# Layer 1 attention: weighted sum by halves of a quarter, a third score slot, low parts shared with GpSimd

### What does this kernel compute?

```python
# x: (4, 128, 64, 64) float32. Layer 0 (group norm, attention over 4096 positions) comes first; layer 1:
xf = x.reshape(b, c, n)                                  # n = 4096
theta = einsum('oc,bcn->bon', theta_w, xf) + theta_b     # 64 channels
phi   = einsum('oc,bcn->bon', phi_w, xf) + phi_b
g     = einsum('oc,bcn->bon', g_w, xf) + g_b
scores = einsum('bci,bcj->bij', theta, phi)              # 4096 x 4096 for each of 4 images
attention = softmax(scores, axis=-1)
out = einsum('bci,bij->bcj', g, attention)
out = einsum('oc,bcn->bon', W_w, out) + W_b
return x + out.reshape(b, c, h, w)
```

### What does the change do?

In each quarter, tile 0 stays whole, tiles 1, 2 and 3 are split (12 of a group's 16 in place of 8). The low parts of tiles 1 and 2 are computed by GpSimd ("P" in KIND), that of tile 3 by VectorE ("D"). The sum of a quarter is made as two halves of 512 columns, one in each bank of pair 1, and each half is added to acc by itself; pair 0 becomes a third score slot. The ring of split tiles grows from 4 to 6. GpSimd weights g for all tiles of a quarter with a few wide instructions in place of many narrow ones; the copy of a chunk of x into x_stage goes by a DMA in place of GpSimd. The orders of all engines are new.

```diff
--- before.py
+++ after.py
@@ -45,25 +45,78 @@
 W_STEP = NM - MT + 4
 PT_RING = 4
 PV_LAG = 2
-WHOLE = (0, 1)
-SPLIT = (2, 3)
+KIND = ('WPPD', 'WPPD', 'WPPD', 'WPPD')
 HALVES = (slice(0, 2), slice(2, 4))
-NW, NS = len(WHOLE), len(SPLIT)
-HL_RING = 4
-
-
-
...
-PE_ORDER = ("SPSPPSSP", "PTSPSPPSS", "PSPSPSPS", "PGSPSSPSP")
-
-
-ACT_ORDER = ("H2 H3 E0 E1 H6 E2 E3".split(), "H3 T0 E0 E1 H6 E2 E3".split(), "H3 E0 E1 H6 E2 E3".split(),
-             "H3 E0 E1 D0 E2 E3 D1".split())
-
-
-DVE_ORDER = ("M0 L2 M1 L3 M2 M3".split(), "L2 T0 M0 L3 M1 A0 M2 M3".split(), "L2 M0 L3 M1 A1 M2 M3".split(),
-             "L2 G0 M0 L3 M1 D0 M2 A2 R0 M3 W0 D1 A3 R1 W1".split())
...
+FIRST_SPLIT = [k.count("W") for k in KIND]
...
+PE_ORDER = ('SSPPPPPPPSSP', 'PPTPSPSPPPSPS', 'PPPPSPPSPSPS', 'PSPPGSPPSSPPP')
+
+USE_SEQ = []
+for quarter in PE_ORDER:
+    for token in quarter:
+        if token in "STG":
+            USE_SEQ.append({"T": "theta", "G": "g"}.get(token, sum(isinstance(u, int) for u in USE_SEQ)))
+assert len(USE_SEQ) == NQ * NT + 2
+
+
+ACT_ORDER = ('H5 H6 E0 E1 H7 E2 E3'.split(),
+             'H5 T0 H6 E0 E1 H7 E2 E3'.split(),
+             'H5 H6 H7 E0 E1 E2 E3'.split(),
+             'H5 H6 H7 E0 E1 D0 E2 E3 D1'.split())
+
+
+
+DVE_ORDER = ('M0 M1 A0 M2 M3'.split(),
+             'A1 L3 M0 T0 A2 M1 M2 M3 L7'.split(),
+             'A3 M0 M1 A4 M2 M3'.split(),
+             'L3 A5 M0 M1 G0 D0 A6 L7 M2 M3 D1 R0 W0 R1 W1 A7'.split())
+
+
+
+POOL_ORDER = ('G1 L5'.split(),
+             'L2 G2 L5 L6'.split(),
+             'G3'.split(),
+             'L1 L2 L5 L6 T0 G4'.split())
...
+        spare = o + 2 * N
+        assert spare + 3 * QW <= 4 * L + 2 * N + PT_RING * 2 * N
+        homes = [2 * L + i * QW for i in range(2 * NQ)] + [spare + i * QW for i in range(3)]
+        extra = sb("split_extra", [P, QW], F32R)
+        homes = [r[:, a:a + QW] for a in homes] + [extra[:, :]]
+        hlh, hll = [homes[2 * i] for i in range(HL_RING)], [homes[2 * i + 1] for i in range(HL_RING)]
...
+        def home_1(uses, b, what, first):
+
+            if first:
+                if isinstance(what, int) and what >= NT and what % 2:
+                    k, i = divmod((what - NT) // 2, 2)
+                    return pair_home(b, i, len(IN_PAIR[i]) + k)
+                return slot_home(uses, first_use_1(what))
+            k, i = divmod(USE_SEQ.index(what), 3)
+            if i < 2:
+                return slot_home(uses, PER_G1 + U_G1 + 2 * k + i)
+            before = uses.in_third() + k
+            return Home(pair[0], s_pair_full[0], before + 1, s_pair_free[0], before, before + 1)
...
+            def x_chunks(b):
+
+                sp.wait_ge(s_x1, b * NG + NG)
+                sp.dma_start(xs[:, :], xr[:, 0:N]).then_inc(s_xs, 16)
+                with sp.Fori(0, NG - 1) as g:
+                    sp.wait_ge(s_w1[1], Groups(sp, b, g, NG)(1, 1))
+                    sp.dma_start(xs[:, :], xr[:, bass.ds(g * N + N, N)]).then_inc(s_xs, 16)
...
-                def pv(n):
-                    q, t = n // NT, n % NT
-                    a = pair[q % 2]
+                    ins.then_inc(home.s_full, 1)
+
+                def pv(q, h, t):
+                    n = q * NT + t
+                    a, c = pair[1][:, h * N:(h + 1) * N], slice(h * N, (h + 1) * N)
                     if t == 0:
-                        pe.wait_ge(s_acc[q % 2], gi(2, CREDIT + q // 2))
-                    if t in WHOLE:
-                        i = WHOLE.index(t)
-                        pe.wait_ge(s_gw, gi(NQ * NW, q * NW + i + 1))
-                        for c in range(2):
-                            ins = mm(a[:, c * N:(c + 1) * N], gwh[q % 2][:, i, :],
-                                     f[:, q, t, c * N:(c + 1) * N], start=(t == 0), stop=False)
-                        ins.then_inc(s_pvf, 1)
+                        pe.wait_ge(s_acc[h], gi(NQ, ADDED + q))
+                    if not is_split(n):
+                        if h == 0:
+                            pe.wait_ge(s_gw, gi(NQ, q + 1))
+                        ins = mm(a, gwh[q % 2][:, t, :], f[:, q, t, c], start=(t == 0), stop=False)
+                        if h == 1:
+                            ins.then_inc(s_pvf, 1)
                     else:
-                        i = SPLIT.index(t)
-                        m = q * NS + i
-                        pe.wait_ge(s_g, gi(NQ * NS, m + 1))
-                        pe.wait_ge(s_lo1, gi(NQ * NS, m + 1))
-                        for part in (hlh, hll):
-                            for c in range(2):
-                                ins = mm(a[:, c * N:(c + 1) * N], ghl[q % 2][:, i, :],
-                                         part[m % HL_RING][:, c * N:(c + 1) * N],
-                                         start=False, stop=(t == NT - 1 and part is hll))
-                        ins.then_inc(s_pvs[m % HL_RING], 1)
+                        m = split_at(n)
+                        if h == 0:
+                            pe.wait_ge(s_g, gi(NQ, q + 1))
+                            pe.wait_ge(s_lo1[kind_at(n)], gi(N_BY[kind_at(n)], low_at(n) + 1))
+                        mm(a, ghl[q % 2][:, t, :], hlh[m % HL_RING][:, c], start=False, stop=False)
+                        ins = mm(a, ghl[q % 2][:, t, :], hll[m % HL_RING][:, c], start=False, stop=(t == NT - 1))
+                        if h == 1:
+                            ins.then_inc(s_pvs[m % HL_RING], 1)
+                        elif t == NT - 1:
+                            ins.then_inc(s_half, 1)
...
-                def add_sum(q):
-                    m = q * NS + NS - 1
-                    dve.wait_ge(s_pvs[m % HL_RING], gi(NQ * NS // HL_RING, CREDIT + m // HL_RING + 1))
-                    dve.wait_ge(s_acc[q % 2], gi(2, CREDIT + q // 2))
-                    dve.tensor_tensor(acc[:, q * QW:(q + 1) * QW], pair[q % 2][:, :], acc[:, q * QW:(q + 1) * QW],
-                                      ALU.add).then_inc(s_acc[q % 2], 1)
+                def add_sum(q, h):
+                    m = split_at((q + 1) * NT) - 1
+                    if h == 0:
+                        dve.wait_ge(s_half, gi(NQ, q + 1))
+                    else:
+                        dve.wait_ge(s_pvs[m % HL_RING], gi(N_SPLIT // HL_RING, CREDIT + m // HL_RING + 1))
+                    dve.wait_ge(s_acc[h], gi(NQ, ADDED + q))
+                    cols = acc[:, q * QW + h * N:q * QW + (h + 1) * N]
+                    dve.tensor_tensor(cols, pair[1][:, h * N:(h + 1) * N], cols, ALU.add).then_inc(s_acc[h], 1)
 
                 def lo(n):
                     q, t = n // NT, n % NT
-                    m = q * NS + SPLIT.index(t)
-                    dve.wait_ge(s_hi1, gi(NQ * NS, m + 1))
+                    m = split_at(n)
+                    dve.wait_ge(s_hi1, gi(N_SPLIT, m + 1))
                     dve.tensor_tensor(hll[m % HL_RING], f[:, q % NQ, t, :], hlh[m % HL_RING].bitcast(F32),
-                                      ALU.subtract).then_inc(s_lo1, 1)
+                                      ALU.subtract).then_inc(s_lo1["D"], 1)
...
+                def g_weights(k):
+
+                    q = k % NQ
+                    if k == NQ:
+                        for half in range(2):
+                            pool.wait_ge(s_w1[half], gi(1, 2))
+                    pool.wait_ge(s_acc[1], gi(NQ, ADDED + k - 1))
+                    pool.wait_ge(s_g, gi(NQ, k))
+                    c = slice(0, FIRST_SPLIT[q])
+                    pool.tensor_tensor(gwh[q % 2][:, c, 0:CI], rows[:, c, :],
+                                       wgt1[:, q, c].unsqueeze(2).broadcast_to([P, c.stop, CI]),
+                                       ALU.mult).then_inc(s_gw, 1)
+                    c = slice(FIRST_SPLIT[q], NT)
+                    hi_half, lo_half = ghl[q % 2][:, c, 0:CI], ghl[q % 2][:, c, CI:P]
+                    pool.tensor_tensor(part[:, c, :], rows[:, c, :],
+                                       wgt1[:, q, c].unsqueeze(2).broadcast_to([P, NT - c.start, CI]),
+                                       ALU.mult).then_inc(s_gt, 1)
+                    pool.wait_ge(s_gt, gi(NQ, k + 1))
+                    pool_copy(hi_half, part[:, c, :],
+                              zeros[:, 0:CI].unsqueeze(1).broadcast_to([P, NT - c.start, CI])).then_inc(s_gh, 1)
+                    pool.wait_ge(s_gh, gi(NQ, k + 1))
+                    pool.tensor_tensor(lo_half, part[:, c, :], hi_half.bitcast(F32), ALU.subtract).then_inc(s_g, 1)
+
+                def lo(n):
+
+                    q, t = n // NT, n % NT
+                    m = split_at(n)
+                    pool.wait_ge(s_hi1, gi(N_SPLIT, m + 1))
+                    pool.tensor_tensor(hll[m % HL_RING], f[:, q % NQ, t, :], hlh[m % HL_RING].bitcast(F32),
+                                       ALU.subtract).then_inc(s_lo1["P"], 1)
```

More of the change, by code:

```diff
@@ L47, with split_at, whole_at, low_at @@
 PV_LAG = 2
-WHOLE = (0, 1)
-SPLIT = (2, 3)
+KIND = ('WPPD', 'WPPD', 'WPPD', 'WPPD')
 HALVES = (slice(0, 2), slice(2, 4))
```

(63 more changed lines are left out.)

141 lines of the change are left out of this document (59 added, 82 removed).

### What does the profiler show before the change?

The page is one execution under the profiler, slowest core; times in us unless marked ns, Lnnn a source line. Parts: engine busy times, 40 slices in busy tenths (PEclk is TensorE's granted clock), DMA queues, the critical chain, the costliest instruction groups (busy, mean ns, idle before and its releaser), DMA issues.

```text
span 3543.4 us, 49211 instructions
## 1 busy us (share of the span) xinstructions
PE 3384.2 (96%) x15368; PEld 2459.7 (69%) x15368; DVE 2703.9 (76%) x3409; ACT 2258.3 (64%) x3785; POOL 873.8 (25%) x1365
## 2 busy tenths in 40 slices
PE   6999999999899999999989999999998999998998
PEld 5878785555678887556568878756556788875665
DVE  6767767888677767888867667779886677668888
ACT  4666666666466666666546666666655666666664
POOL 1121213333111121333302112233330212124333
PEclk9999999999999999999999999999999999999999
DMA  1000000000100000000010000000001000000001
GB/s 54 0 0 0 0 1 1 0 0 23 49 0 0 0 0 1 1 0 0 30 43 0 0 0 0 1 1 0 0 36 37 0 0 0 0 1 1 0 0 48
DMA packets 8634, 28.83 MB, mean 8 GB/s; under 512 B 2786, under 2 KB 3426, under 8 KB 8034
## 3 DMA queue, kind: packets, MB, share of 16 engines
q1 hardware_dynamic: 7296, 27.53, 2.1%
q10 hardware_dynamic: 1250, 0.23, 0.0%
HBM read 19.37 MB, written 8.39 MB: 8 GB/s over the span
## 4 chain that ended last, share of the span: by engine, by line
PE 78%; DVE 11%; issue 7%; ACT 3%; POOL 1%; DVEq 0%; SPq 0%; ACTq 0%; DMA 0%; POOLq 0%
PE score_slot L394 20%; PE bank_pair L413 13%; PE bank_pair L545 8%; PE score_slot L485 7%; PE bank_pair L423 7%; PE bank_pair L425 7%; PE bank_pair L424 7%; DVE st L873 5%; PE bank_pair L555 3%; DVE acc L938 2%; DVE operands_r L945 1%; PE score_slot L441 1%; ACT work L666 1%; PE score_slot L589 1%; PE score_slot L524 1%
## 5 line engine op out<-in xcount | busy, mean ns | idle before, releaser
L882 DVE TENSOR_TENSOR operands_r<-bank_pair,operands_r 128x512 fp32r<-128x512 f32 x1024 | 706.8, 691 | 542.9 <-ACT operands_r L676 539.2
L676 ACT ACTIVATE operands_r<-bank_pair 128x512 fp32r<-128x512 f32 x1024 | 612.2, 598 | 601.9 <-PE bank_pair L413 595.5
L394 PE MATMUL score_slot<-operands_r 128*128 128x512 f32 x3072 | 841.3, 409 | 9.8 <-ACT work L655 9.2
L666 ACT ACTIVATE work<-score_slot,st 128x1024 f32<-128x1024 f32 x488 | 544.4, 1115 | 407.4 <-DVE st L873 399.3
L485 PE MATMUL score_slot<-operands_r 128*128 128x512 f32 x1952 | 621.9, 441 | 42.0 <-ACT work L666 33.9
L873 DVE TENSOR_REDUCE st<-score_slot 128x1 f32<-128x1024 f32 x488 | 596.1, 1221 | 82.3 <-PE score_slot L485 73.3
L413 PE MATMUL bank_pair<-ident,work 128*128 128x128 f32 x4096 | 616.5, 273 | 2.2
L912 DVE TENSOR_REDUCE st<-score_slot 128x1 f32<-128x1024 f32 x496 | 606.0, 1222 | 14.0 <-PE score_slot L394 7.2
L394 PEld LDWEIGHTS score_slot<-operands_r 128*128 128x128 f32 x3072 | 540.7, 189 | 108.7 <-ACT work L655 10.0
L413 PEld LDWEIGHTS bank_pair<-ident,work 128*128 128x128 f32 x4096 | 504.6, 140 | 155.9 <-DVE operands_r L882 30.1
L655 ACT ACTIVATE work<-score_slot,st 128x1024 f32<-128x1024 f32 x512 | 569.3, 1112 | 32.9 <-DVE st L912 23.8
(11 more groups left out here) (145 smaller groups left out, 2992.6 us busy)
## 6 DMA issues: line engine op xcount, KB each, us to landing
work<-in_x SPq DMA_DIRECT2D x20, 512.0 KB, 5.8
x_residual<-in_x SPq DMA_DIRECT2D x4, 2048.0 KB, 7.8
out<-x_residual SPq DMA_DIRECT2D x16, 512.0 KB, 3.4
wk_sb<-wk_t ACTq DMA_DIRECT2D x1, 64.0 KB
wo_sb<-wo_t ACTq DMA_DIRECT2D x1, 64.0 KB
wq_sb<-wq_t SPq DMA_DIRECT2D x1, 64.0 KB
wv_sb<-wv SPq DMA_DIRECT2D x1, 64.0 KB
wth_sb<-theta_w_t ACTq DMA_DIRECT2D x1, 32.0 KB
```

Of the source, the lines that this page charges most:

```text
L394: ins = mm(s[:, c * N:(c + 1) * N], a[:, t * P:(t + 1) * P], kk[:, q * QW + c * N:q * QW + (c + 1) * N], start=first, stop=last)
L666: act.activation(f[:, q, t, :], home.bank[:, :], ACT.Exp, bias=nm1[:, q, t:t + 1], accum_out=z1[:, q, t:t + 1]).then_inc(home.s_free, 1)
L676: act.activation(pth[n % PT_RING], t_bank[n % 2], ACT.Copy).then_inc(s_hi, 1)
L882: dve.tensor_tensor(ptl[n % PT_RING], t_bank[n % 2], pth[n % PT_RING].bitcast(F32), ALU.subtract).then_inc(s_lo[n % 2], 1)
```

### What were the times without the change?

| what | value |
|---|---|
| measured time, three runs | 3541.59, 3545.38, 3546.19 us |
| span of the profiled execution | 3543.4 us |
| busy in it | PE 3384.2 (96%), DVE 2703.9 (76%), ACT 2258.3 (64%), POOL 873.8 (25%) |
| chain that ended last | PE 78%, DVE 11%, issue 7%, ACT 3%, POOL 1% |
| one steady group of layer 1 | 41.4 us (the same piece of the chain of waits starts at 711.94 and 753.34) |
| whole-tile matmuls (L545) | 485.1 us busy in the span |
| split-tile matmuls (L555) | 280.9 us busy |
| VectorE add or subtract with a PSUM operand | 128x512: 691 ns (L882); 128x1024: 1212 ns (L938, the add to acc) |

### What was predicted before the run?

TensorE was to stay the fullest engine at 36.5 us per steady group; with about 2 us of waits the period was 38.5, 2.9 less, so over 32 groups 3545 - 93 = 3452 us, range 3385 to 3530.

### Faster or slower?

The edit cost 1.7% of the run time.

| kernel | median us | runs | ratio to before, 95% interval |
|---|---|---|---|
| before | 3543.49 | 4 | |
| changed | 3604.05 | 4 | 1.0166 [1.0154, 1.0179] |

What follows compares the result with a forecast made beforehand.

Steps and rivals of the forecast that it cites:

- The work terms: Steady group of layer 1: TensorE loses 3.2 us to 36.5, VectorE comes to 34 to 36, ScalarE 32.3, GpSimd some 30.
- With about 2 us of waits, as now, the period ends near 38.5 us: Steady group of layer 1: TensorE's 36.5 us plus unchanged waits gives a period 2.9 us shorter, 93 us over 32 groups.
- It fits, if its order holds nobody up: GpSimd per group: eight low parts of 2.38 us, 19 us, with its other work some 30 us, fit within the period.
- 1 us of delay for each of VectorE's four large subtracts: The four remaining subtracts per group meet GpSimd instructions of 2.4 us: 4 us in all, of which half shows.
- The other side: GpSimd's late low parts delay exponentials, VectorE's subtracts queue: each group loses 1.5 us, 3593 us; chance of slower 0.14.
- The third slot lets scores run ahead: Score slots in layer 1's groups: a third slot lets scores run ahead; no separate size given.

### Why was the prediction wrong?

The forecast was 3452 us, 93 us faster; the kernel took 3604 us, 60 us slower than before.

**The main cause.** At the end of each group TensorE runs dry: it waits for the chain from the last row maxima over exponentials, row sums and reciprocals to GpSimd's weighted g, and the clock falls to half behind the pauses. With the wait for the weights alone taken away (quarter 0 of the next group weighted with ones, all work kept) the kernel took 3489.9 us, 114 us less than the changed kernel and 54 less than before. In the first 17 us from the product that makes g, TensorE idled 1.3 us before the change, 4.2 us after it, and 2.6 us with the wait gone; in the rest of the group it idled 0.6 to 0.8 us in all three.

**In a steady group** (from one product that makes g to the next; of the seven such intervals in an image the last six, 24 in all) the parts follow so: 38.74 us without the wait; 41.25 with the wait, but with the clock held up by extra matmuls, which may cost something themselves; 42.67 in the changed kernel, with the wait and the low clock. Before the change it was 41.37. So the wait used up what the change had saved, and the low clock behind it made the group slower than before. The gains of the single runs overlap and are not to be added.

**Not all of the slowdown lies there.** Of the 65.5 us between the two profiled spans the steady groups hold 31. Another 28 arise where layer 1 starts in each image, up to the second product that makes g. No run gave these back as a whole: with the clock held up they were still there, and without the wait for the weights the stretch up to the first product was as long as in the changed kernel (29.3 to 30.2 us, 25.0 before). Their cause stays open.

**The work terms were near.** The sum gave TensorE 36.5 us per group, VectorE 34 to 36, ScalarE 32.3 and GpSimd about 30. In a group of 42.13 us they were busy 37.2 (part of it at half clock), 33.4, 30.6 and 30.2. In a group at full clock, without the wait, TensorE was busy 35.35. Twelve split tiles in place of eight did take TensorE's work away, 4.2 us where 3.2 were forecast, and the low parts cost GpSimd 2.40 us each beside the 2.38 of the forecast.

**The step that failed: "With about 2 us of waits, as now, the period ends near 38.5 us".** The waits were carried over from the kernel before as a constant. They are not one: they are what is left of a chain of other engines after TensorE's own work has covered it. The last weight was ready 13.1 us after the product that makes g before the change and 12.3 us after it, so the chain hardly became shorter, while TensorE's work beside it did. In the group of 42.13 us TensorE idled 4.96 us, where the forecast had 2. The cover also went: before, two whole tiles with weights of their own, made ahead of the last row maximum, kept TensorE busy for 1.88 us each while GpSimd split the rest; now one half of one whole tile (0.86 us at full clock) comes ahead of the first split one. Making the weights of the whole tile early again, and nothing else, left the time at 3602.6 us: the first sum came earlier, and the second waited 2.69 us for the split g. That the cover is what is missing is read from the two traces; no run put a second whole tile back. In the run without the wait a group took 38.74 us, beside the 38.5 of the forecast, but that agreement is partly luck: TensorE was busy 35.35 us in place of 36.5 and idle 3.39 in place of 2. And 38.5 was taken over 32 groups, though each image has only seven intervals from group to group and a start that became longer.

**The clock was not in the sum.** TensorE was busy 1.37, 1.20 and 0.61 us in three slices of 2 us, and then the granted clock was 0.50, the 1.2 GHz level, in the stretch where the sums begin. The loss over the span rose from 21 to 94 us of full clock. With 13 overwritten extra matmuls per group put into the pauses, the loss was 29 us and the time 3575.2 us, 29 us less with more work done. So about half of the slowdown goes with the clock: all of what the steady groups had lost against before (41.25 us with the clock held up, 41.37 before, 42.67 after the change). The other half lies in the starts of layer 1.

**"It fits, if its order holds nobody up", said of GpSimd, was the right doubt, priced too low.** The prediction took 1 us of delay for each of VectorE's four large subtracts, of which half would show. These were hardly delayed (means 1.21 and 1.29 us against 1.34 before). The subtract of 2.09 us from which the price was taken had waited 1.0 us for GpSimd and ended 1.09 us after it, not with it. What was held was a subtract of 128x8 ahead of the last two row maxima, which the weights need: 2.20 us in place of 0.17, behind two GpSimd low parts in a row. With these two nearly taken away, the last weight was ready 10.5 us after the product that makes g, in place of 12.3. With the copies of theta put between the two low parts, same work, the kernel took 3563.2 us, 41 less (39 if each kernel is taken by its ratio to before); with 960 of the 1024 columns of these two low parts left out it took 3533.9, 70 less. The Trainium skill says this of the port in "SBUF — State Buffer", section "Who interferes with whom": a VectorE instruction with two SBUF inputs and a GpSimd instruction that reads SBUF exclude one another for the whole instruction, a reduction is not concerned. The trace agrees, down to eight columns; row maxima, which are reductions of a PSUM tile, took 1.22 us before the change and 1.22 after it, with GpSimd busy for 30.2 of 42.1 us in place of 14.5 of 41.4.

**The other side was forecast with nearly the right size and half of the mechanism.** It said 1.5 us lost per group and 3593 us, through exponentials that wait for GpSimd's low parts and VectorE's subtracts that queue behind them. A group did lose 1.5 us (41.2 to 42.7), and one small subtract did queue. But between 600 and 800 us ScalarE shows no wait for a low part, so the near size is luck: in these 200 us it waited 29.2 us for a whole-tile sum, because a whole tile is now given up at the fifth sum of a quarter, and 24.5 us for row maxima. TensorE waited 3.8 us for low parts, VectorE's and not GpSimd's.

**"The third slot lets scores run ahead" did not show at the group's end.** TensorE waited for a slot 13.1 us in 200 (5.2 before the change). Running the sums tile by tile, so that tile 0 is given up at the second sum, was no cure: 3781.1 us, as the first sum of a quarter then waits for the adds of the last (20.9 us in 200). What the third slot is worth by itself was not tried.

What stays open: the 28 us where layer 1 starts, 7 per image. The order of the first scores and of g differs there, the first weighted sum of the first image starts 41.9 us after GpSimd's last spread of weights in place of 35.4, and nothing was tested on this alone. Open too is how much the kernel before would gain without its own wait for the weights.

### What carries over to other kernels?

When work is taken off the engine that is fullest on average, look up the stretch where it waits for a chain of the others, and ask what covered that chain: the work that is taken away may be the cover. Carry waits over from the old profile only for stretches whose chain and cover stay the same. Before large instructions go to GpSimd, list VectorE's small two-input instructions on the critical chain that they can meet, and place the large ones elsewhere: here the place of one entry was worth 41 us. And when a run gives back only part of a loss, look up in its trace which groups it mended before naming the rest.

### What did the runs show of the hardware?

- More work made the kernel faster: 13 extra matmuls per group in TensorE's pauses kept the granted clock at 1.00 in the steady groups and took 29 us off 3604.
- A low clock is no cost by its length alone: 65 us less of lost clock (93.9 to 29.3) bought 29 us. A steady group took 41.25 us with no clock lost, 42.1 with 1.7 us lost and 43.2 with 3.4 us lost.
- A VectorE subtract of 128x8 with both inputs in SBUF lasted 2.20 us beside GpSimd's low parts of 2.4 us, and 0.17 us without them. It ended at 624.22 us and GpSimd's low parts at 624.20: what it took was set by what GpSimd had begun, not by its own size.
